# Two-layer decoder on one core: mLSTM gates split between stages, spreads on two row groups, head norm from unscaled values

### Which function is being tuned?

```python
gin = concatenate([q, k, v], -1)              # q = x, k = v = context
ig, fg = gin @ W_i + b_i, gin @ W_f + b_f     # 4 heads each
cum = cumsum(log_sigmoid(fg))                 # over tokens
log_D = where(tril, cum[s] - cum[t] + ig[t], -inf)
m = max(log_D, -1)
C = (q_h @ k_h.T) / sqrt(64) * exp(log_D - m)
n = maximum(abs(C.sum(-1)), exp(-m))
h = (C / (n + 1e-6)) @ v_h
hn = (h - mean(h)) * rsqrt(var(h) + eps) * weight   # over the 64 of a head
x = layernorm(x + hn)
```

### What was edited?

The gate logits are split. The context's part and the bias are computed in the attention stage ahead (`context_gates`, into SBUF `context_gates`), where in layer 0 ScalarE and in layer 1 VectorE copies it out of PSUM; key and value are the same context, so their weights are added in the setup. In the mLSTM stage only x's part is multiplied, and VectorE adds the two. The gate rows exist twice, on partitions 0 to 3 and 32 to 35, so the plain spread reads the one copy and the masked spread the other. The plain spread alternates between two PSUM banks, the spread of head h+1 is issued after the scores of head h, and values of a head have a bank of their own. The head norm is taken from values that are not divided: with denominator n the normed value is (v - mean) / sqrt(var + eps n^2). VectorE computes statistics, GpSimd the power, VectorE a shift, ScalarE applies scale and shift, and VectorE multiplies by the weight and adds x. VectorE's order is: weigh the scores of head h, shift of head h-3, statistics of head h-2.

```diff
@@ -52,7 +52,7 @@
 W1_SLOTS, RAW_SLOTS, Y_SLOTS, ID_SLOTS = 3, 5, 3, 8
 PARTS1 = 2 * 2 * W1_SLOTS * PAIR1 + 2 * 2 * DC * BLOCK + 2 * 2 * 8 * BLOCK
 
-FG_ROW = 32
+FG_ROW, COPY_ROW, GATES = 64, 32, 100
 C0 = 6 * P
 W0 = 2 * C0
 PARTS0 = 2 * 4 * C0 + 2 * DC * S + 2 * 2 * S
@@ -138,10 +137,11 @@
         self.WA = sb("WA", [P, DC, 5 * D])
         self.WOA = sb("WOA", [P, DC, D])
         self.lam = sb("lam", [P, H0])
-        self.gate = [sb(f"gate{i}", [P, 6, FG_ROW + NH]) for i in range(2)]
-        self.gate_bias = [sb(f"gate_bias{i}", [NH, 2]) for i in range(2)]
+        self.gate = [sb(f"gate{i}", [P, 4, GATES]) for i in range(2)]
+        self.gate_bias = [sb(f"gate_bias{i}", [GATES, 1]) for i in range(2)]
+        self.context_gates = sb("context_gates", [GATES, S])
         self.norm_w = [sb(f"norm_w{i}", [P, D]) for i in range(2)]
-        self.sel = sb("sel", [NH, NH, P])
+        self.sel = sb("sel", [COPY_ROW + NH, NH, P])
         self.WR0 = sb("WR0", [P, DC, E0])
         self.rb0 = sb("rb0", [P, E0])
         self.WR1 = sb("WR1", [P, DC, E1])
@@ -375,6 +376,8 @@
                     dve.tensor_copy(core.maskT_bf[:, :], maskTf)
                     dve.tensor_copy(core.below_bf[:, :], belowf)
                     dve.tensor_scalar(core.norm_w[1][:, :], core.norm_w[1][:, :], 1.0, None, ALU.add)
+                    for i in range(2):
+                        dve.tensor_tensor(core.gate[i][:, 2:4, :], core.gate[i][:, 2:4, :], gate_v[i], ALU.add)
                 dve.wait_ge(kerple_ready, h + 2)
                 last = dve.tensor_scalar(core.KF[:, :, h, :], core.KF[:, :, h, :], sp[:, 2, h:h + 1], par[:, 2, h:h + 1],
                                          ALU.mult, ALU.add)
@@ -502,12 +507,15 @@
                         last = pe.matmul(ps[PROJ[t % 2] + i][:, 0:w], core.XT[:, k, t * P:(t + 1) * P],
                                          core.WA[:, k, 512 * i:512 * i + w], start=(k == 0), stop=(k == DC - 1))
                 last.then_inc(proj, 1)
+            context_gates(pe, core, 0, ps[1]).then_inc(cg, 1)
             for t in range(TT):
                 pe.wait_ge(q3, t + 1)
                 for i in range(4):
                     n = 4 * t + i
                     if n >= 4:
                         pe.wait_ge(ev[n % 2], (n - 4) // 2 + 1)
+                    elif n == 1:
+                        pe.wait_ge(cgc, 1)
                     for j in range(4):
                         pair = 4 * (i % 2) + j
                         last = pe.transpose(ps[n % 4][:, j * P:(j + 1) * P],
@@ -584,6 +592,9 @@
             core.own_act(act, last)
             for t in range(TT):
                 act.activation(AMP[:, t, :], AMP[:, t, :], ACT.Ln, bias=1.0).then_inc(lnp, 1)
+            act.wait_ge(cg, 1)
+            act.activation(core.context_gates[:, :], ps[1][0:GATES, :], ACT.Identity,
+                           bias=core.gate_bias[0][:, :]).then_inc(cgc, 1)
 
             act.wait_ge(absph, TT)
             act.activation(SN, SN, ACT.Sin, scale=math.pi)
@@ -708,6 +719,13 @@
 
 
 
+def context_gates(pe, core, which, bank):
+
+    for c in range(DC):
+        last = pe.matmul(bank[0:GATES, :], core.gate[which][:, DC + c, :], core.CT[:, c, :], start=(c == 0), stop=(c == DC - 1))
+    return last
+
+
 def mlstm(core, which, name, head_eps, prefetch=None):
     nc, ps = core.nc, core.ps
     a = core.arena()
@@ -717,11 +735,14 @@
     DD = a.take(4, S)
     CC = a.take(2, 10 * P)
     XZ = a.take(NH, S)
-    DN, RD = a.take(16), a.take(16)
-    HH = Arena(core.work, core.size).take(TT, NH, DH)
+    HN = Arena(core.work, core.size).take(TT, NH, DH)
+    DN, EQ, NB = a.take(16), a.take(16), a.take(16)
     ST, MV, RS = a.take(16, 6), a.take(16, 2), a.take(16)
     assert a.at <= W0_AT, a.at
     offs = [0, 4 * P, 7 * P, 9 * P]
+    U, M, VB = (4, 3), 5, (0, 1, 2, 6)
+    g, gc = slice(0, COPY_ROW + NH), slice(COPY_ROW, COPY_ROW + NH)
+    fg = slice(FG_ROW, GATES)
 
     turn = turn_x(core, name)
     xz = core.sem(name + "_padded_q_ready")
@@ -761,7 +783,6 @@
                 n = slice(TT * h, TT * (h + 1))
                 pool.wait_ge(hv, h + 1)
                 pool.wait_ge(*((xz, NH) if h == 0 else (hr, h)))
-                core.own_pool(pool, pool.tensor_scalar(RS[:, n], MV[:, n, 1], head_eps, None, ALU.add))
                 pool.tensor_tensor(RS[:, n], RS[:, n], core.mhalf[:, 0:TT], ALU.pow).then_inc(hr, 1)
             pool.wait_ge(hr, NH)
             norm.all_pool(pool)
@@ -770,9 +791,8 @@
         def _(pe):
             turn.pe(pe)
             pe.wait_ge(turn.ready, 2)
-            for c in range(6):
-                rhs = core.XT[:, c, :] if c < 2 else core.CT[:, c % 2, :]
-                last = pe.matmul(ps[4][0:FG_ROW + NH, :], core.gate[which][:, c, :], rhs, start=(c == 0), stop=(c == 5))
+            for c in range(DC):
+                last = pe.matmul(ps[4][0:GATES, :], core.gate[which][:, c, :], core.XT[:, c, :], start=(c == 0), stop=(c == DC - 1))
             last.then_inc(gates, 1)
             pe.wait_ge(rows, 1)
 
@@ -782,45 +802,45 @@
                                         core.ident[0:NH, 0:NH])
                 last.then_inc(cols, 1)
 
-            columns(ps[6], NA)
-
             def spread(h):
 
+                if h >= 2:
+                    pe.wait_ge(dd, TT * (h - 1))
                 if h >= 1:
-                    pe.wait_ge(dd, 4 * h)
-                pe.matmul(ps[4][:, :], core.sel[:, h, :], NMR[0:NH, :], start=True, stop=True)
-                pe.matmul(ps[5][:, :], core.sel[:, h, :], NMR[0:NH, :], start=True, stop=False)
-                pe.matmul(ps[5][:, :], core.ident_bf[:, :], free(core.maskT_bf[:, :], (0, TT), (1, P)),
+                    pe.wait_ge(dg, h)
+                pe.matmul(ps[U[h % 2]][:, :], core.sel[0:NH, h, :], NMR[0:NH, :], start=True, stop=True)
+                pe.matmul(ps[M][:, :], core.sel[gc, h, :], NMR[gc, :], start=True, stop=False)
+                pe.matmul(ps[M][:, :], core.ident_bf[:, :], free(core.maskT_bf[:, :], (0, TT), (1, P)),
                           start=False, stop=True).then_inc(nm, 1)
 
             def scores(h):
                 pe.wait_ge(xz, h + 1)
                 for j in range(TT):
-                    m = 4 * h + j
+                    m = TT * h + j
                     if m >= 2:
                         pe.wait_ge(cc, m - 1)
                     pe.matmul(ps[6 + m % 2][:, j * P:S], core.CT[:, h // 2, j * P:(j + 1) * P],
                               XZ[:, h, j * P:S], start=True, stop=True).then_inc(qk, 1)
 
             def values(h):
-                pe.wait_ge(cc, 4 * (h + 1))
-                if h >= 1:
-                    pe.wait_ge(taken, h)
+                pe.wait_ge(cc, TT * (h + 1))
                 for it in range(TT):
                     for j in range(it + 1):
                         o = offs[j] + (it - j) * P
-                        last = pe.matmul(ps[it][:, h * (DH + 1):(h + 1) * (DH + 1)], CC[:, h % 2, o:o + P],
+                        last = pe.matmul(ps[VB[h]][:, it * (DH + 1):(it + 1) * (DH + 1)], CC[:, h % 2, o:o + P],
                                          core.CV[:, j, h, :], start=(j == 0), stop=(j == it))
                 last.then_inc(pv, 1)
 
+            columns(ps[6], NA)
+            spread(0)
+            pe.wait_ge(rows, 2)
+            columns(ps[7], NL)
+            pe.wait_ge(at, 1)
+            pe.wait_ge(en, 1)
             for h in range(NH):
-                spread(h)
-                if h == 0:
-                    pe.wait_ge(rows, 2)
-                    columns(ps[7], NL)
-                    pe.wait_ge(at, 1)
-                    pe.wait_ge(en, 1)
                 scores(h)
+                if h + 1 < NH:
+                    spread(h + 1)
                 if h >= 1:
                     values(h - 1)
             values(NH - 1)
@@ -829,32 +849,48 @@
         def _(act):
             turn.act(act)
             act.wait_ge(absf, 1)
-            core.own_act(act, act.activation(AF[0:NH, :], AF[0:NH, :], ACT.Exp, scale=-1.0))
-            act.activation(AF[0:NH, :], AF[0:NH, :], ACT.Ln, bias=1.0).then_inc(lnf, 1)
+            core.own_act(act, act.activation(AF[g, :], AF[g, :], ACT.Exp, scale=-1.0))
+            act.activation(AF[g, :], AF[g, :], ACT.Ln, bias=1.0).then_inc(lnf, 1)
             act.wait_ge(cols, 2)
             act.activation(EN, ps[7][:, 0:16], ACT.Exp).then_inc(en, 1)
             act.wait_ge(at, 1)
-            for h in range(NH):
+
+            def decay(h):
                 act.wait_ge(nm, h + 1)
                 for j in range(TT):
-                    m = 4 * h + j
+                    m = TT * h + j
                     if m >= 4:
                         act.wait_ge(cc, m - 3)
                     bias = AT[:, 4 * j + h:4 * j + h + 1]
-                    last = act.activation(DD[:, m % 4, j * P:(j + 1) * P], ps[5][:, j * P:(j + 1) * P], ACT.Exp, bias=bias)
-                    if j < TT - 1:
```

(138 more changed lines are left out.)

### What did one profiled run look like?

The page is one execution under the profiler, slowest core; times in us unless marked ns, Lnnn a source line. Parts: engine busy times, 40 slices in busy tenths (PEclk is TensorE's granted clock), DMA queues, the critical chain, the costliest instruction groups (busy, mean ns, idle before and its releaser), DMA issues. The chain is left out here.

```text
span 3401.9 us, 46531 instructions
## 1 busy us (share of the span) xinstructions
PE 2700.0 (79%) x15976; PEld 1883.2 (55%) x15976; DVE 1824.6 (54%) x3935; ACT 1382.5 (41%) x3071; POOL 967.5 (28%) x952
## 2 busy tenths in 40 slices
PE   4879889963879889964878889855878899748994
PEld 2547466742547456732447556633456566538994
DVE  4653357743654457743654357644554467644555
ACT  4615255512624245413524355414423355315662
POOL 1016311212016312211026212211035222117773
PEclk8969889966979889966969889967978899968997
DMA  2004000000003000000003000000003000007774
GB/s 72 6 14 136 1 1 1 1 18 15 4 26 127 0 1 1 1 19 14 20 13 124 1 1 1 1 19 14 20 29 108 0 1 1 1 24 236 221 220 132
DMA packets 86782, 139.88 MB, mean 41 GB/s; under 512 B 30038, under 2 KB 49184, under 8 KB 85516
## 3 DMA queue, kind: packets, MB, share of 16 engines
q1 hardware_dynamic: 81116, 124.88, 11.8%
q0 software_dynamic: 5440, 12.10, 1.1%
HBM read 124.49 MB, written 12.60 MB: 40 GB/s over the span
## 5 line engine op out<-in xcount | busy, mean ns | idle before, releaser
L1779 POOL TENSOR_TENSOR work<-work,KF 128x512 f32<-128x512 f32 x160 | 202.5, 1265 | 711.8 <-PE ps L1836 710.6
L1859 PEld LDWEIGHTS ps<-W2B,work 128*128 128x128 f32 x2560 | 303.9, 195 | 124.9 <-ACT work L1983 91.5
L1103 PE MATMUL ps<-parts 128*128 128x512 f32 x1440 | 352.9, 407 | 23.2 <-DVE work L1277 15.6
L1859 PE MATMUL ps<-W2B,work 128*128 128x64 f32 x2560 | 325.8, 281 | 14.0 <-DVE work L2031 14.0
L1103 PEld LDWEIGHTS ps<-parts 128*128 128x128 f32 x1440 | 281.7, 197 | 97.1 <-issue 37.3
L1110 POOL TENSOR_TENSOR parts<-work,parts 128x256 fp32r<-128x256 f32 (+1 forms) x252 | 283.8, 1141 | 64.3 <-ACT parts L1553 43.2
L1983 ACT ACTIVATE work<-work 128x512 f32<-128x512 f32 x320 | 195.3, 630 | 217.4 <-DVE work L2053 217.3
L2053 DVE TENSOR_TENSOR work<-ps,TB 128x512 f32<-128x512 f32 x320 | 205.2, 682 | 94.5 <-PE ps L1849 93.8
L1849 PE MATMUL ps<-work,W1S 64*128 64x512 f32 x640 | 180.6, 640 | 17.1 <-DVE work L2053 17.1
L2041 DVE TENSOR_TENSOR work<-work 128x512 f32<-128x512 f32 x144 | 183.7, 1275 | 1.7
L263 ACT COPY XT<-ps 128x512 f32<-128x512 f32 x24 | 14.1, 586 | 410.6 <-PE ps L254 410.6
(11 more groups left out here) (294 smaller groups left out, 5399.6 us busy)
## 6 DMA issues: line engine op xcount, KB each, us to landing
work<-in_w_e_dram SPq DMA_DIRECT2D x184, 256.0 KB, 3.2
work<-in_w_e_dram SPq DMA_DIRECT2D x40, 768.0 KB, 4.4
work<-in_w_qkv_dram SPq DMA_DIRECT2D x4, 3072.0 KB
work<-gates_dram SPq DMA_DIRECT2D x32, 256.0 KB, 3.5
tokens_dram<-X SPq DMA_DIRECT2D x8, 512.0 KB, 4.4
work<-results_dram SPq DMA_DIRECT2D x8, 512.0 KB, 5.4
work<-in_x_dram SPq DMA_DIRECT2D x5, 512.0 KB, 5.7
R<-in_ctx_dram SPq DMA_DIRECT2D x4, 512.0 KB, 4.0
```

The lines of the kernel that those rows point to most:

```text
L1103: last = pe.matmul(out, self.W[a][slot][:, at(k):at(k) + P], rhs(b, k), start=start and n == 1, stop=stop and n == 3 * len(ks))
L1779: pool.tensor_tensor(SC[:, 8 * g:8 * g + 8], SC[:, 8 * g:8 * g + 8], core.KF[:, v // 4:v // 4 + 8], ALU.add).then_inc(kf, 1)
L1859: last = pe.matmul(ps[5][:, o:o + 64], HG[:, (2 * n + hf) % 4, (3 - j) * P:(4 - j) * P], core.W2B[:, :], start=True, stop=True)
```

### What were the times without the change?

| | |
|---|---|
| median time | 3398.72 us |
| profiled execution, own time | 3403.68 us |
| its span in the trace | 3401.9 us |
| TensorE matmul busy | 2700.0 us (79%) |
| VectorE busy | 1824.6 us (54%) |
| ScalarE busy | 1382.5 us (41%) |
| GpSimd busy | 967.5 us (28%) |
| granted TensorE clock, mean | 0.851 of full |
| stretch 166 to 238 us (first mLSTM stage): span, PE busy, DVE busy, clock | 72.00, 51.61, 35.19 us, 0.65 |
| stretch 238 to 355 us (dense experts after it): span, PE busy, clock | 117.00, 101.04 us, 0.86 |

### What happened to the run time?

The edit saved 3.5% of the run time.

The changed kernel took 3278.89 us (median of 4 runs, 3275.36 to 3294.77) against 3399.77 us before: ratio 0.9653, 95% interval 0.9619 to 0.9688. The forecast was 3320 us, range 3285 to 3352: the direction was right, the gain about 42 us too small.

What follows compares the result with a forecast made beforehand. TensorE was taken as the serial resource of the mLSTM head loop, with a dependent engine chain before it. Gains of 89 us, less 8 for copies and 3 for the clock, gave 3320 us, range 3285 to 3352.

Steps and rivals of the forecast that it cites:

- Gates: Before the mLSTM head loop: moving the eight context passes (3.6 us) to attention stages lets VectorE begin earlier, gaining 3.4 us a stage.
- Spreads: mLSTM head loop: a head's two selections overlap with the second on partitions 32 to 35, gaining 5.0 us a stage.
- End: End of the mLSTM stage: 2.04 us wait goes, tail falls from 6.2 to 5.5 us; gain about 2.7 us a stage.
- The last head's values: End of the mLSTM head loop: they wait 2.04 us for VectorE, then run 4.50 us; only the wait was to go.
- Sum of the mLSTM stages: Eight mLSTM stages: 11.1 us gained in each, 89 us, less another 3 us for more of the loop at low clock.
- the charge for the eight attention stages: Attention stages: TensorE's moved context passes fall into waits; the new copy costs 1 us a stage, 8 us in all.

### Why was the prediction right in direction and too small?

Main cause of the 121 us: the change shortens the chain of each mLSTM stage. Its eight stages sum to 460.58 us instead of 556.33, 95.75 of the 122.9 us by which the profiled spans differ. The second cause, 27.12 us, is the clock of layer 1's attention, whose code the change touched only by two fp32 matmuls and one copy.

- **Gates.** Forecast 3.4 us a stage, 27 us in all, since VectorE waits for the context passes. The stretch up to VectorE's first add shrank by 29.0 us. Right in sum, uneven in the stages: in the first stage the remaining passes ran at the low clock (3.25 us for four instead of 1.91) and the gain was 2.1 us.
- **Spreads.** Forecast 5.0 us a stage, 40 us, since the two selections would overlap when their rows lie on different partitions. They do: together they take 1.1 us at the high clock and 2.3 at the low one, in series 2.0 and 3.8. The forecast's rows didn't show its 1.9 us in series at the high clock: that pair took 1.12 and 1.84 us and began high and ended low. The first spread alone gained 1.7 us a stage, as forecast. With the second selection put back on the first one's partitions, the mLSTM stages of the changed kernel grew by 45.5 us.
- **End.** Forecast 2.04 us for the vanished wait and 0.7 us for the norm chain, 21.6 us in all. The wait went in all eight stages (16.3 us). The norm chain gained 2.8 us of 5.6. The durations that the forecast lists for it add up to 5.2 us and not to the 5.5 that it states; the chain took 5.87, for VectorE was still adding an earlier head and began the last statistics 0.37 us late, the listed parts took 5.3 us, and the hand-overs between the engines the rest.
- **The last head's values, taken over at 4.50 us.** The forecast priced the wait ahead of them and held their own time fixed. Before, TensorE was idle for 2.04 us and they then took 4.50 us in seven of eight stages; without the wait they took 2.40 us in all eight, 16.2 us less in sum. That hid a shortfall: the stretch from the first scores to the end of the values gave 49.4 us, of which the wait and these values are 32.5, so that the rest gave 16.9 where the later spreads were to give 26.4. Undoing the pairing cost 32.8 us in that stretch; why the whole change gained less there stays open.
- **Sum of the mLSTM stages.** Forecast 89 us less 3 us; measured 95.75, 10 of the 42 us by which the forecast fell short. The 3 us were taken off for more of the loop at the low clock. In fact the low-clock time in the loops fell from 145 to 111 us, and from 348 to 279 us in the whole stages (from their mean clock). So part of the 95.75 us goes with the clock. One code in two kernels gives a price: with 66.8 us less at the low clock its mLSTM stages took 29.4 us less, 0.44 us for each. By that estimate at most 30 of the 95.75 us go with the clock, and the greater part with the shorter work.
- **The step that failed: the charge for the eight attention stages.** The forecast expected the moved matmuls to fall into waits, at no cost or gain, and charged 1 us a stage for the new copy, +8 us. Measured +1.7 us in layer 0 and -27.1 us in layer 1, together -25.4: 33 us off, nearly all the rest of the missing 42. I priced the moved matmuls as filler of an idle time that costs nothing, and never asked what that idle time did to TensorE's clock. In a layer-1 attention stage TensorE was idle for 3.51 us before it turned the probabilities of the first query tile, and over the 17 us that begin in this idle time the granted clock was 0.54, with TensorE busy for 15.06 us of them: 0.70 us for a group of value matmuls that takes 0.44 us at the high level. With the context gates in the gap it was idle for 1.77 us and the clock stayed high.

What shows it: with the context gates moved out of that gap, to an earlier place of the same stage, all four stages went back to 332.7 to 334.4 us and the kernel took 3301.67 us. With two unused fp32 matmuls in the gap of the kernel before, two of the four stages fell to 324 to 326 us and the kernel gained 0.36% (interval 0.21 to 0.51%). In all profiled kernels together, the low clock followed the gap in eight of eight stages where nothing filled it and in 8 of 24 where it was filled. So the filled gap is needed, but isn't enough: it also depends on when the stage runs against the changes of the clock. With the gate split alone three of four stages stayed at 331 us with the gap filled; when six unused VectorE operations delayed the start of TensorE's work by 2 us, all four took 324 to 327 us (one had before), and the kernel went from 3359.63 us (ratio 0.9882 to the kernel before) to 3335.23 (0.9814). In that run the clock fell during the context gates and had risen before the transposes; the idle time ahead of these was then 0.19 us, so moment and length of the gap aren't separated. A delay with nothing in the gap wasn't tried.

The Trainium skill, TensorE: Matmul & The Clock Gate, Part 1, says that the activity window is free-running and doesn't start with the kernel. That would make equal code fall into the low clock or not by its moment, and the traces agree: the eight mLSTM stages of the changed kernel, which run the same code, took 52.63 to 62.01 us. When exactly a stage escapes wasn't settled; no run varied the delay finely.

That the changed kernel hit the good moment in all four attention stages is partly chance of its stage lengths: the kernel that had all of the change but the new values and norm filled the same gap and escaped in one of four stages, and was 58.8 us slower. By its profiled span it was 60.3 us slower: 27.3 us came from there and 37.5 from the mLSTM stages, and the other stages gave 4.5 back. The prediction's range, 67 us wide, held no term for this: one code alone moved by 29 us in its mLSTM stages between two kernels (460.58 and 431.18 us).

### What carries over to other kernels?

Before moving TensorE work into an idle stretch, look at the granted clock and at the durations of equal instructions behind that stretch: the idle time may be free and the half clock behind it not, so that a filler is worth more than its own time. Price such a chain at both clock levels and widen the range by the number of stages that could flip. For spreads with few contracted rows, a copy of the rows on partitions 32 and up made two of them run at once here (4 rows each: 1.1 us for two instead of 2.0).

### What did the hardware show that was not expected?

- TensorE can be busy and stay at the low clock: in the kernel before, from 182.09 to 200.50 us it was busy for 18.09 of 18.41 us, some 8 us of it with 4-row spreads, and the granted clock was 0.50 throughout. After, 15.51 busy of 16.00 us in the same loop had 1.00.
- Idle time of the same length, 1.77 us, was followed by the low clock in one stage and not in another.
- A wait of 2.04 us ahead of the last head's values cost as much again behind it: they took 4.50 us in seven of eight stages, and 2.40 us in all eight without the wait.
- Unused work made the kernel faster twice: two fp32 matmuls in each layer-1 attention stage by 0.36%, six VectorE operations by about 0.7% (ratio 0.9814 against 0.9882, in different comparisons with the kernel before).
